# Weighting the rows of a segment sum once per group of edges instead of once per pair of group and block

**Profile.** The page is one execution under the profiler, slowest core; times in us unless marked ns, Lnnn a source line. Parts: engine busy times, 40 slices in busy tenths (PEclk is TensorE's granted clock), DMA queues, the critical chain, the costliest instruction groups (busy, mean ns, idle before and its releaser), DMA issues. The chain is left out here.

```text
span 10818.8 us, 196558 instructions
## 1 busy us (share of the span) xinstructions
PE 7104.4 (66%) x41828; PEld 5939.6 (55%) x41829; DVE 6319.2 (58%) x11929; ACT 1733.5 (16%) x5113; POOL 6381.2 (59%) x7772
## 2 busy tenths in 40 slices
PE   5777777777658647767777763799857662016663
PEld 3666666666547536656666653577546662006552
DVE  3333333333467845555555552688856668997776
ACT  1000000000021123333333330122320000001100
POOL 2665556556138545555555556788546667866662
PEclk9999999999979867777777775899978986558876
DMA  3555555555437424445445445799647774337774
GB/s 110 163 165 162 163 161 166 162 160 165 119 91 211 135 92 152 154 149 152 152 149 155 150 150 171 231 270 271 172 108 195 195 197 132 84 81 214 211 204 113
DMA packets 1900760, 1741.28 MB, mean 161 GB/s; under 512 B 163488, under 2 KB 1624918, under 8 KB 1900486
## 3 DMA queue, kind: packets, MB, share of 16 engines
q1 hardware_dynamic: 1217548, 819.30, 25.5%
q10 hardware_dynamic: 496940, 471.17, 16.4%
q0 software_dynamic: 186160, 449.72, 14.5%
HBM read 1287.92 MB, written 453.29 MB: 161 GB/s over the span
## 5 line engine op out<-in xcount | busy, mean ns | idle before, releaser
L1162 POOL DMA_INDIRECT sorted<-m_rows,srci x1612 | 1656.3, 1027 | 1261.1 <-SPq L1149 474.5
L1596 POOL DMA_INDIRECT z_xg<-table,srci x1664 | 1787.8, 1074 | 873.4 <-issue 645.8
L464 POOL DMA_INDIRECT g_xg<-table,srci x1612 | 1581.9, 981 | 1047.2 <-DVE g_es L566 585.4
L483 PE MATMUL g_psg<-g_wg,g_eT 128*128 128x136 f32 x3224 | 1047.5, 473 | 87.7 <-issue 85.8
L500 PE MATMUL g_psx<-scores,g_hot 128*128 x3608 | 835.5, 362 | 337.5 <-DVE e_score L591 337.0
L500 PEld LDWEIGHTS g_psx<-scores,g_hot 128*128 128x128 f32 x3608 | 806.8, 329 | 365.4 <-issue 365.3
L1221 PE MATMUL m_psx<-held,m_hot 128*128 x3608 | 739.7, 351 | 348.8 <-issue 223.3
L483 PEld LDWEIGHTS g_psg<-g_wg,g_eT 128*128 128x128 f32 x3224 | 775.9, 322 | 292.4 <-issue 292.0
L1462 PE MATMUL n_ps<-n_row,n_oh 128*128 128x257 f32 x3712 | 880.6, 388 | 82.6 <-DVE n_row L1438 68.3
L1632 PE MATMUL z_ps<-z_tab,z_ohlo 128*128 128x200 bf16 x4992 | 690.7, 272 | 307.3 <-DVE z_e L1750 222.5
L1660 PE MATMUL z_ps<-z_wrow,z_oh 128*128 128x132 f32 x3712 | 631.2, 329 | 384.0 <-issue 201.8
(11 more groups left out here) (412 smaller groups left out, 13126.6 us busy)
## 6 DMA issues: line engine op xcount, KB each, us to landing
n_row<-sorted SPq DMA_DIRECT2D x464, 520.0 KB, 4.4
z_buf<-gathered ACTq DMA_DIRECT2D x464, 256.0 KB
g_keys<-dst_row ACTq DMA_DIRECT2D x451, 256.0 KB
ag_buf<-gated SPq DMA_DIRECT2D x451, 256.0 KB, 3.2
m_keys<-dst_row ACTq DMA_DIRECT2D x451, 256.0 KB
gathered<-z_xg SPq DMA_DIRECT2D x416, 256.0 KB
gated<-g_y SPq DMA_DIRECT2D x403, 256.0 KB
g_eT<-in_attr_t SPq DMA_DIRECT2D x402, 256.0 KB
```

The source lines that it names most:

```text
L464: nc.gpsimd.indirect_dma_start(out=xg[:, u, j, :], out_offset=None, in_=v.table[:, :], in_offset=bass.IndirectOffsetOnAxis(ap=v.srci[:, t: ...
L483: last = nc.tensor.matmul(psg[u % 2][:, h, j * W:(j + 1) * W], eT[:, u, (h * H + j) * P:(h * H + j + 1) * P], wg[:, :], start=False, stop= ...
L1162: nc.gpsimd.indirect_dma_start(out=v.sorted[:, :], out_offset=bass.IndirectOffsetOnAxis(ap=place[:, t:t + 1], axis=0), in_=rows[:, u, j, : ...
L1596: nc.gpsimd.indirect_dma_start(out=xg[:, u, j, :], out_offset=None, in_=v.table[:, :], in_offset=bass.IndirectOffsetOnAxis(ap=v.dsti[:, t: ...
```

**Old kernel.**

| what | us |
|---|---|
| median of 3 runs | 10857.43 |
| lowest and highest | 10855.6, 10865.42 |
| profiled execution, its own time | 10820.8 |
| its span | 10818.8 |
| first and last start of a weighting on GpSimd (L835) | 3139.1, 3696.1 |
| first and last start of a matmul of this stage (L912) | 3144.0, 3704.5 |

**Computes.**

```python
exp_scores = jnp.exp(e - max_per_node[col])
sum_per_node = jax.ops.segment_sum(exp_scores, col, num_segments=num_nodes)
attn = exp_scores / jnp.maximum(sum_per_node[col], 1e-12)
msg = src * edge_gate * attn[..., None]
out_heads = jax.ops.segment_sum(msg.reshape(msg.shape[0], -1), col, num_segments=num_nodes)
out = out_heads + x
```

**Change tried.** Loads, weightings and copies of the weights now run over the 403 groups instead of the 451 steps; the ring of `buf` and `wrow` is indexed by the group, that of `oh` still by the step. A load waits for the weighting eight groups earlier. A second part of SyncE, six groups behind the loads, reads from row 3 of `steps` how many steps are done when a group has had its last one, waits for TensorE to have done that many, and raises `s_free`, for which GpSimd and ScalarE wait. TensorE reads the group and the slot of each step (rows 0 and 2 of `steps`), waits for the group's weighting and copy with the value it read, and takes its moving rows from the slot by an address made at run time. VectorE's code is as before.

```diff
--- before.py
+++ after.py
@@ -811,10 +811,10 @@
 def stage_aggregate(nc, v, name, rows, keys, steps, n_steps, groups, weights, heads, acc):
 
 
-    R = 8
+    R = SLOTS
     s_z, s_ld, s_oh = v.sem(name + "_z"), [v.sem(f"{name}_ld{u}") for u in range(R)], v.sem(name + "_oh")
     s_w, s_wc, s_mm, s_add = v.sem(name + "_w"), v.sem(name + "_wc"), v.sem(name + "_mm"), v.sem(name + "_add")
-    s_up = v.sem(name + "_up")
+    s_up, s_free = v.sem(name + "_up"), v.sem(name + "_free")
     width = C + heads
     with ExitStack() as mem:
         sb = lambda n, sh, d=F32: mem.enter_context(nc.sbuf_tensor(name + n, sh, d))
@@ -825,37 +825,33 @@
         count_up = mem.enter_context(nc.psum_tensor(name + "_up", [P, 512], F32))
         src = rows.rearrange("(t p) c -> p t c", p=P)
         with nc.Block() as block:
-            def load(queue, k, u, g):
-                if later(k, R):
-                    queue.wait_ge(s_w, k - R + 1)
-                queue.dma_start(buf[:, u, :, :], src[:, ds(g * G, G), 0:C]).then_inc(s_ld[u], 16)
-
-            def weigh(engine, queue, k, u, use, g):
-                queue.wait_ge(s_ld[u], use * 16 + 16)
-                engine.tensor_tensor(
-                    wrow[:, u, :, 0:C].rearrange("p t (h c) -> p t h c", h=heads),
-                    buf[:, u, :, :].rearrange("p t (h c) -> p t h c", h=heads),
-                    weights[:, ds(g * G, G), 0:heads][:, :, :, None].broadcast_to([P, G, heads, C // heads]),
-                    ALU.mult).then_inc(s_w, 1)
-
-
             @block.sync
             def _(sp):
-                def loads(k, u, use):
-                    g = step_value(nc, sp, steps, 0, k, groups - 1)
-                    load(sp, k, u, g)
-
-                pipeline(sp, n_steps, (loads, 0), ring=R)
+                def load(g, u, use):
+                    if later(g, R):
+                        sp.wait_ge(s_w, g - R + 1)
+                    sp.dma_start(buf[:, u, :, :], src[:, ds(g * G, G), 0:C]).then_inc(s_ld[u], 16)
+
+                def ready(g, u, use):
+                    if later(g, R):
+                        done = sp.value_load(steps[0:1, 3, ds(g - R, 1)], min_val=1, max_val=n_steps)
+                        sp.wait_ge(s_mm, done)
+                    sp.sem_inc(s_free, 1)
+
+                pipeline(sp, groups, (load, 0), (ready, 6), ring=R)
 
             @block.gpsimd
             def _(pool):
-                def weighted(k, u, use):
-                    g = step_value(nc, pool, steps, 0, k, groups - 1)
-                    if later(k, R):
-                        pool.wait_ge(s_mm, k - R + 1)
-                    weigh(nc.gpsimd, pool, k, u, use, g)
-
-                pipeline(pool, n_steps, (weighted, 0), ring=R)
+                def weighted(g, u, use):
+                    pool.wait_ge(s_free, g + 1)
+                    pool.wait_ge(s_ld[u], use * 16 + 16)
+                    nc.gpsimd.tensor_tensor(
+                        wrow[:, u, :, 0:C].rearrange("p t (h c) -> p t h c", h=heads),
+                        buf[:, u, :, :].rearrange("p t (h c) -> p t h c", h=heads),
+                        weights[:, ds(g * G, G), 0:heads][:, :, :, None].broadcast_to([P, G, heads, C // heads]),
+                        ALU.mult).then_inc(s_w, 1)
+
+                pipeline(pool, groups, (weighted, 0), ring=R)
 
             @block.vector
             def _(dve):
@@ -890,26 +886,26 @@
             def _(act):
                 nc.scalar.preload_act_table(ACT.Copy)
 
-                def put(k, u, use):
-                    g = step_value(nc, act, steps, 0, k, groups - 1)
-                    if later(k, R):
-                        act.wait_ge(s_mm, k - R + 1)
-                        act.wait_ge(s_z, 1)
+                def put(g, u, use):
+                    act.wait_ge(s_free, g + 1)
                     nc.scalar.activation(wrow[:, u, :, C:width], weights[:, ds(g * G, G), 0:heads],
                                          ACT.Copy).then_inc(s_wc, 1)
 
-                pipeline(act, n_steps, (put, 0), ring=R)
+                pipeline(act, groups, (put, 0), ring=R)
 
             @block.tensor
             def _(pe):
                 def sums(k, u, use):
+                    g = pe.value_load(steps[0:1, 0, ds(k, 1)], min_val=0, max_val=groups - 1)
+                    slot = step_value(nc, pe, steps, 2, k, R - 1)
                     pe.wait_ge(s_oh, k + 1)
-                    pe.wait_ge(s_w, k + 1)
-                    pe.wait_ge(s_wc, k + 1)
+                    pe.wait_ge(s_w, g + 1)
+                    pe.wait_ge(s_wc, g + 1)
                     if later(k, 4):
                         pe.wait_ge(s_add, k - 3)
                     for j in range(G):
-                        last = nc.tensor.matmul(ps[u % 4][:, 0:width], oh[:, u, j, :], wrow[:, u, j, 0:width],
+                        last = nc.tensor.matmul(ps[u % 4][:, 0:width], oh[:, u, j, :],
+                                                flat(wrow[:, ds(slot, 1), j, 0:width]),
                                                 start=(j == 0), stop=(j == G - 1))
                     last.then_inc(s_mm, 1)
 
```

**Estimate beforehand.** VectorE and TensorE together were taken to bound the stage, at 1.265 us a pair; 1.01 us of products plus 0.43 us of unhidden reads made 1.44 us, 79 us more over 451 pairs: 10940 us, range 10845 to 11100.

**Outcome.** Run time went up by 3.6%.

| | before | after |
|---|---|---|
| median of 8 runs, us | 10856.51 | 11241.38 |
| lowest and highest, us | 10829.71, 10883.99 | 11230.98, 11282.24 |
| span of the profiled execution, us | 10818.8 | 11227.7 |
| first and last start of a matmul of the stage, us | 3144.0, 3704.5 | 3147.4, 4096.0 |

The ratio is 1.036 (95% interval 1.0342 to 1.0377): 385 us slower. The stage grew from 560.5 to 948.6 us, by 388 us, which is the whole of it. A step takes 948.6 / 451 = 2.10 us instead of 1.24.

A forecast was written before the change was run, and what follows sets the result against it.

The forecast's parts named there:

- GpSimd's saved work is worth nothing: On GpSimd: 48 of 451 weightings fewer, 51 us, but it waits for TensorE, so nothing of that is on the path.
- the reads on TensorE decide: On TensorE: two added reads per pair lengthen it from 1.265 to 1.44 us, 79 us more; chance of slower 0.62.
- 1.01 + 0.43 = 1.44 us: TensorE's time per pair: 1.01 us of products plus 0.43 us of reads not hidden, against the present 1.265 us.
- The 1.06 us: Time two reads would want of TensorE's sequencer per pair, taken from ScalarE's activation starts elsewhere in this kernel.
- three fifths: Share of TensorE's two reads, about 1.06 us a pair, assumed to hide behind products already queued.
- with nothing hidden: On TensorE: no part of the reads hides behind products, 2.07 us a pair and 363 us more.
- The way to a time that isn't slower: TensorE's queue hides the reads wholly, a pair stays at 1.265 us, about 10855 us; chance of within 0.2% 0.28.
- The rival that the traces suggest: From the experiments: the group-wise ring, freed through SyncE, holds GpSimd and so TensorE; time near 11240 us; no chance given.

**Why the prediction was wrong.**

**The main cause.** The new code makes TensorE's sequencer, not the array, the slowest part of the stage. In every one of the 451 steps it makes two reads of the step table, checks one, works out two values to wait for and four addresses, and that takes 2.01 us in a row (2.11 with the turn of the loop, once in eight steps), while the products' weight loads take 0.99 us. With two such reads (both checked) put into the kernel before and nothing else changed, the kernel took 11242.18 us (one run) beside 10935.47, 307 us more; with the changed kernel's group-wise work kept but TensorE reading one value alone without a check, its other read and its waits for the group moved to SyncE, it took 10942.07 us, level with the kernel before (ratio 0.9996 to 1.0021). The change itself cost 385 us, and its stage grew by 388.

**That GpSimd's saved work is worth nothing: nothing speaks against it.** 48 weightings of 1.06 us went, 42 us of GpSimd's busy time, and no kernel with them gone was faster. In the kernel before GpSimd waited 88 us for TensorE to free slots, so it was ahead. But it isn't shown by a run of its own: in each kernel without the 48, TensorE, ScalarE or SyncE had more to do than before.

**That the reads on TensorE decide, and that the time is slower: right in direction.** Forecast were 79 us and a range up to 11100 us; measured were 385 us and 11241.38 us, outside the range.

**The step that failed** is the one step time, "1.01 + 0.43 = 1.44 us": products, plus what of 1.06 us of reads doesn't hide behind them. Two things are wrong in it.

- Its size. The 1.06 us were taken from ScalarE in another stage, from the start of one activation at 5001.09 us to the start of the next at 5002.15, as if two reads lay between. The first of them began ahead of that stretch, at 5000.9 (its records stand below the list); from there to the next activation it was about 1.3 us on ScalarE already. On TensorE the bare reads are 0.30 us each, but around them stand a range check (a register operation of 0.15 us and an assertion), two additions for the waits, a wait of its own, and an address per product, each of 0.03 to 0.05 us plus the gaps between them. From the start of the group's read to the next weight load are 1.56 us, and handing over four products with an address before each takes 0.45 us more. The term was 1.06 us and measured 2.01.
- Its form. Here sequencer work and array work don't add, nor does a fixed share of one hide behind the other (the "three fifths" had no row behind them): the slower of the two sets the pace. Without run-time addresses the sequencer hands over the four products within 0.1 us and starts the next read while the array has nearly all of them before it, so the products are free. A step costs the largest of 0.99 us (array), about 1.24 us (the step before, in which VectorE sets the pace) and the sequencer's sum. By that rule one unchecked read with four addresses, 1.16 to 1.19 us and with the loop's turn 1.28 on the mean, costs next to nothing: its stage took 575 us against 560.5. The two reads of the change, 16.87 us for eight steps or 2.11 a step, cost 0.87 us a step over the 1.24 of before, 392 us in all; the stage grew by 388. The clock has no share in it that shows: eight steps took 16.87 us at a granted clock of 1.00 and 16.95 us at 0.76.

The two reads in the records of ScalarE's sequencer, kernel before, 5000.3 to 5002.2 us:

```profile
L365 ACTq TENSOR_LOAD <-steps_e x1: 280/280/280, 5000.9 to 5000.9; - x1
...
L1261 ACTq TENSOR_LOAD <-steps_e x1: 282/282/282, 5001.3 to 5001.3; - x1
```

The prediction also gave 2.07 us a step and 363 us "with nothing hidden". That this lies near the measured 2.10 and 388 is luck: it is 1.01 us of products plus 1.06 us of reads, while the products were hidden wholly and the sequencer alone took the time.

The Trainium skill, page "TensorE: Matmul & The Clock Gate", section "Architectural detail: the array is 16× 32×32, not 1× 128×128", gives TensorE a queue 64 deep. The trace with two reads at fixed addresses agrees as far as it goes: the whole step is queued 0.1 us after its first weight load. But the depth didn't help there, for the sequencer was the slower one: 1.84 us a step against 0.99. The Trainium skill, page "DMA: Bandwidth & Descriptors", section "Latency and other measured facts", puts the floor of a `tensor_load` at about 600 ns. Here the bare read was 304 ns, which decides for this kernel; with its register work and check it was about 0.7 us.

**The way to a time that isn't slower,** the reads hidden wholly at about 10855 us, is nearly what happens when there is only one: with the slot's read alone, unchecked, the ratio to the kernel before was 1.0008, with the group's read alone and fixed addresses 1.0024 (1.0009 to 1.0039). Two reads don't fit, with run-time addresses or without.

**The rival that the traces suggest,** slots freed too late because SyncE frees them by groups, isn't the cause: with the loads and the freeing left as the change has them and only the slot's read and the addresses gone from TensorE, the kernel took 10969.04 us (ratio 1.0009 to 1.0039). The 510 us that GpSimd waited for SyncE inside the stage are mostly TensorE's slowness passed on. But in that run SyncE's own work, 11.48 us for eight groups or 1.43 a group, set GpSimd's pace, and all the weightings took 570 us against 557 in the kernel before. So freeing through SyncE was the next limit, and by itself would have kept the stage from any gain. Of that run's 34 us over the kernel before, the stage accounts for about 8 (568 against 560.5); the rest is open.

**What to carry to other kernels.**

Count the sequencer of each engine as a worker of its own: per turn of a loop add up the reads, checks, register operations, separate waits and run-time addresses from its own rows in the trace, and set that sum beside the engine's work; the larger one is the pace. A turn of the loop itself belongs to the sum. A lookup that doesn't fit on one engine can be made by one whose sequencer has room: here SyncE read the index, waited on TensorE's behalf and raised a plain count, and the loss was gone. And before work is taken off an engine, look at what it waits for: one that already waits for others to free its slots, as GpSimd did here, is not the one that sets the pace.

**What the runs showed of the hardware.**

- A read of one number into a register takes 0.30 us on TensorE and VectorE and 0.27 us on SyncE; a range check brings it to about 0.7 us on TensorE, more than twice the bare read.
- Matmuls at fixed addresses cost TensorE's sequencer almost nothing (in the kernel with two reads alone the next read starts 0.1 us after the first of four), with an address made before each about 0.45 us for four.
- Issuing one load from SyncE takes 0.37 us of its sequencer; with a checked read and the work around both a group takes 1.37 us.
- The turn of a loop lengthens TensorE's step from 2.01 to 2.55 us, once in eight steps; the branch alone is 0.207 us.
- With the sequencer as the slower part, half rate on TensorE cost next to nothing: 16.95 us for eight steps at a granted clock of 0.76, 16.87 at 1.00.
- Idle time that the profile puts down to another engine's instruction can be the engine's own sequencer: in the kernel with two reads alone the 0.85 us before a step's weight loads is booked to VectorE, while TensorE's sequencer makes its second read and its waits.
